# Two fused blocks on eight cores: the crop in 18 tiles of its own, its covariance product between units, and staging by four tiles

**Trace summary.** One profiled execution on the slowest core, in us unless ns is written; L12 is line 12 of the kernel. 1 busy time (PEld: TensorE's weight loads), 2 busy tenths in 40 slices (PEclk: granted clock), 3 DMA queues, 4 the chain that ended last, 5 costly groups with the idle time before them and its releaser, 6 DMA issues.

```text
span 225.1 us, 3692 instructions; the slowest of 8 cores (220.5 to 225.1 us)
## 1 busy us (share of the span) xinstructions
PE 201.1 (89%) x1468; PEld 141.9 (63%) x1468; DVE 166.3 (74%) x299; ACT 102.4 (45%) x153; POOL 41.4 (18%) x48
## 2 busy tenths in 40 slices
PE   2778969999999869987999199999999999999991
PEld 2334423444445757523759078899998888888881
DVE  4579959999922988798917956666667999995451
ACT  4345536756702594699909457778652000000000
POOL 2000000000000101100000101000007999996000
PEclk9999996999999999999999769999999999999999
DMA  7999599999999940000040699999996999999995
GB/s 175 272 314 333 209 316 325 346 330 298 208 206 191 188 120 3 0 1 0 3 93 0 125 180 210 208 204 154 225 166 124 371 337 343 336 347 340 352 361 205
DMA packets 62817, 47.95 MB, mean 213 GB/s; under 512 B 55632, under 2 KB 56144, under 8 KB 61136
## 3 DMA queue, kind: packets, MB, share of 16 engines
q1 hardware_dynamic: 60928, 40.90, 72.9%
q10 hardware_dynamic: 1872, 6.82, 8.7%
HBM read 17.30 MB, written 16.78 MB: 151 GB/s over the span
## 4 chain that ended last, share of the span: by engine, by line
PE 51%; DVE 8%; ACT 5%; issue 1%; DVEq 0%
PE TP L824 15%; PE G L824 8%; PE ROW L824 6%; PE X L824 4%; PE G L841 4%; PE MAT L824 4%; ACT parts L371 2%; DVE kept L498 2%; PE COL L849 2%; PE X L841 2%; ACT kept L429 2%; PE G L957 2%; PE G L958 1%; DVE parts L660 1%; PE ROW L855 1%; DVE kept L658 1%
## 5 line engine op out<-in xcount | busy, mean ns | idle before, releaser
L895 PE MATMUL G<-parts 128*128 128x512 f16 x96 | 37.7, 393 | 1.5 <-DVE parts L550 1.5
L371 ACT ACTIVATE parts<-xs 128x1024 f16<-128x1024 f32 x24 | 24.5, 1052 | 22.4 <-DMA xs<-in_x 19.8
L550 DVE TENSOR_TENSOR parts<-xs,parts 128x1024 f16<-128x1024 f32 x24 | 28.4, 1219 | 7.8 <-ACT parts L371 7.8
L896 PE MATMUL G<-parts 128*128 128x384 f16 x96 | 32.1, 335 | 0.0
L371 ACT ACTIVATE kept<-xs 128x512 f16<-128x512 f32 (+1 forms) x44 | 28.4, 701 | 7.2 <-DMA xs<-kept 3.6
L498 DVE TENSOR_TENSOR kept<-xs,kept 128x512 f16<-128x512 f32 x36 | 23.0, 687 | 4.4 <-ACT kept L371 3.8
L365 POOL TENSOR_TENSOR xs<-xs,kept 128x512 f32<-128x512 f32 x14 | 17.8, 1271 | 29.6 <-ACT xs L371 29.6
L824 PE MATMUL TP<-wsp,xs 128*128 128x256 f16 x180 | 21.8, 272 | 0.0
L895 PEld LDWEIGHTS G<-parts 128*128 128x128 f16 x96 | 9.6, 100 | 15.6 <-issue 4.6
L824 PEld LDWEIGHTS TP<-wsp,xs 128*128 128x128 f16 x180 | 17.6, 99 | 2.6
L824 PE MATMUL G<-wf,xs 128*128 128x256 f16 x156 | 18.2, 273 | 0.0
(11 more groups left out here) (241 smaller groups left out, 342.3 us busy)
## 6 DMA issues: line engine op xcount, KB each, us to landing
xs<-in_x SPq DMA_DIRECT2D x13, 1024.0 KB, 22.6
out<-xs SPq DMA_DIRECT2D x18, 512.0 KB, 7.8
out<-xs ACTq DMA_DIRECT2D x13, 512.0 KB, 8.5
xs<-in_x SPq DMA_DIRECT2D x6, 512.0 KB, 8.7
kept<-in_L_conv_w SPq DMA_DIRECT2D x2, 256.0 KB, 3.6
out<-xs SPq DMA_DIRECT2D x2, 256.0 KB, 3.4
xs<-kept SPq DMA_TRANSPOSE x26, 5.1
b1c<-in_L_conv_b SPq DMA_DIRECT2D x1, 1.0 KB, 20.3
```

What stands on the lines that cost most here:

```text
L371: copy = lambda o, i: nc.scalar.activation(o, i, ACT.Copy)
L550: tt(half_of(gr)[:, :, C:2 * C], x_g, half_of(gr)[:, :, 0:C], ALU.subtract).then_inc(l_done, 1)
L895: mm(G0[:, :], h[:, 0:P], h, **io)
L896: last = mm(G1[:, 0:3 * P], h[:, P:C], h[:, P:2 * C], **io)
```

**Old kernel.**

| measure | value |
|---|---|
| median of 3 runs | 227.3 us (226.24 to 244.1) |
| span of the profiled execution, slowest core | 225.1 us |
| spans of the eight cores | 220.5 to 225.1 us |
| mean granted TensorE clock, by core | 0.977 to 0.992 |
| TensorE matmul busy | 201.1 us (89%) |
| VectorE busy | 166.3 us (74%) |
| ScalarE busy | 102.4 us (45%) |
| GpSimd busy | 41.4 us (18%) |
| DMA transposes | 26, median 5.1 us from issue to landing |

**Task.**

```python
def gn(v):                       # 32 groups of 8 channels, over all positions
    return (v - mean(v)) / sqrt(var(v) + 1e-5)

# layer 0: channel attention of one image, q = gn(x) as (16384, 256)
s = q.T @ q                      # (256, 256) Gram matrix
x = x + gamma * (q @ softmax(s)) + q

# layer 1: second-order gate
y = gn(x)
xs = y[40:88, 40:88, :].reshape(256, 2304)   # flat reshape: a row is 9 positions x 256 channels
cov = xs @ I_hat @ xs.T                      # centred covariance, (256, 256)
A = cov / trace(cov)
ZY = 0.5 * (3 * I - A); Y = A @ ZY; Z = ZY
for _ in range(3):
    ZY = 0.5 * (3 * I - Z @ Y); Y = Y @ ZY; Z = ZY @ Z
r = 0.5 * Y @ (3 * I - Z @ Y) * sqrt(trace(cov))
g = mean(r, axis=-1)                         # 256 values
g = sigmoid(w2 @ relu(w1 @ g + b1) + b2)     # only the middle taps of the 3x3 convolutions matter
out = x + g * y
```

**Change tried.** The image is laid out anew. Above and below the crop a partition holds 40 consecutive positions; beside it there are six blocks of five tiles; the crop's 48x48 positions have 18 tiles of their own, as two halves of nine planes, loaded in eight pieces. With nine consecutive positions on a partition, each plane is one column block of the reshaped crop. There are nine units of up to 512 columns instead of twelve, read and written in contiguous blocks, and the column sum is a running sum on VectorE that TensorE finishes. The planes' Gram products stand between the units. An S step now splits four tiles, and between the units there are none; the covariance stages keep one, every second half of the Newton steps has two, the others one. Early steps go from 26 to 25, late pairs from 38 to 39. The channel sums of the first pass are made for two groups at a time.

```diff
+TOP, SIDES, CROPPED, BOTTOM = 0, 40, 70, 88
+EDGE = BOTTOM - CROPPED
+PLANES = EDGE // 2
+ROWS = 3
+BLOCK = 5
+SIDE_BLOCKS = [(SIDES + BLOCK * i, i // 2, i % 2) for i in range(2 * ROWS)]
+
+
+PIECES = [(0, 0, 5, 0, 0, 0, 9), (0, 80, 3, 1, 6, 0, 9),
+          (1, 0, 5, 2, 3, 0, 9), (1, 80, 1, 1, 33, 0, 9),
+          (1, 96, 1, 0, 45, 0, 3), (1, 96, 1, 1, 0, 3, 6), (1, 112, 1, 1, 42, 0, 6), (1, 112, 1, 2, 0, 6, 3)]
+HALF_PIECES = [[p for p in PIECES if p[0] == f] for f in range(2)]
...
+KEPT = range(17, 17 + KEEP)
+
+RING_PAIRS = list(range(56, 64))
+T_PAIRS = [0, 1, 2, 3]
+STAGED = [AG * g for g in range(2, 17)] + [100, 104, 108]
+STAGED_OF = {t // 2 + i: s for s, t in enumerate(STAGED) for i in range(2)}
 STAGES = 4
-
-
-DVE_SUMS = tuple(range(1, 25, 2))
+EARLY_PAIRS = T_PAIRS + RING_PAIRS + [44, 45] + [46, 47] + list(range(35, 44))
...
+LATE_PAIRS = [48, 49] + list(range(4, 35)) + list(range(50, 56))
+DVE_EARLY = 11
+
+DVE_SUMS = (2, 5, 8, 11, 14, 15, 18, 19, 22, 23, 26, 27)
 PE_SUMS = tuple(g for g in range(GROUPS) if g not in DVE_SUMS)
+PE_BATCHES = [PE_SUMS[i:i + 2] for i in range(0, len(PE_SUMS), 2)]
...
-UNIT_ROWS = 9
-UNITS = [(r, min(UNIT_ROWS, CROP - r)) for r in range(0, CROP, UNIT_ROWS)]
-CROPMM = [(u, m) for u in range(len(UNITS)) for m in range(KB)]
+UNITS = [(m, 2 * i, 2) for i in range(PLANES // 2) for m in range(KB)] + [(None, PLANES - 1, 1)]
...
-CHAIN = [("asm", "RRRRRR", GRAM_BANKS), ("rank", "RRTT", MAX_BANKS), ("max", "TT", MAX_BANKS), ("sw", "E", TP_BANKS),
-         ("crop", "SSEEE", CROP_BANKS), ("cov", "SSSSEE", TP_BANKS), ("casm", "SSSSEE", COV_BANKS), ("norm", "SS", ROOT_BANKS)]
-CHAIN += [(f"n{i}", "SSE", ROOT_BANKS) for i in range(6)] + [(f"v{i}", "SSE", ROOT_BANKS) for i in range(4)]
-CHAIN += [("w1", "SSEE", ROOT_BANKS), ("w2", "SSEE", ROOT_BANKS), ("gate", "EE", ROOT_BANKS), ("last", "EE", ROOT_BANKS)]
+CHAIN = [("asm", "RRRRRR", GRAM_BANKS), ("rank", "RRTT", GRAM_BANKS), ("max", "TT", GRAM_BANKS), ("sw", "S", TP_BANKS),
+         ("c2", "E", TP_BANKS),
+         ("crop", "E", TP_BANKS), ("cov", "SE", TP_BANKS), ("casm", "EEE", COV_BANKS), ("norm", "SE", ROOT_BANKS)]
+CHAIN += [(f"n{i}", "SSE" if i % 2 else "SE", ROOT_BANKS) for i in range(6)] + [(f"v{i}", "SE", ROOT_BANKS) for i in range(4)]
+CHAIN += [("w1", "SEE", ROOT_BANKS), ("w2", "SEE", ROOT_BANKS), ("gate", "EE", ROOT_BANKS), ("last", "EE", ROOT_BANKS)]
...
-        crop_banks = [X0, G0, G1]
+        crop_banks = [X0, COL, MAT]
...
+        def crop_parts(k, a, j, n):
+
+            return part(k, a)[:, CROPPED:CROPPED + EDGE, :].rearrange("p (f j) c -> p j f c", f=2)[:, j:j + n]
...
+        def in_dram(t, t0, n):
+
+            tokens = t.rearrange("b h w c -> (b h w) c")
+            for first, rows in ((TOP, tokens[0:CR0 * W_, :]), (BOTTOM, tokens[(CR0 + CROP) * W_:N, :])):
+                if first <= t0 < first + CR0:
+                    return rows.rearrange("(p t) c -> p t c", t=CR0)[:, t0 - first:t0 - first + n, :]
+            _, s, side = SIDE_BLOCKS[(t0 - SIDES) // BLOCK]
+            w0 = side * (CR0 + CROP)
+            return t[0, CR0:CR0 + CROP, w0:w0 + CR0, :].rearrange("(a s) (g t) c -> s a g (t c)", s=ROWS, t=BLOCK)[s]
...
+        def piece(t, p):
+
+            f, p0, nb, s, w0, j0, nj = p
+            rows = t[0, CR0:CR0 + CROP, CR0 + w0:CR0 + w0 + nb * nj, :].rearrange("(a s) (b j) c -> s a b (j c)", s=ROWS, b=nb)[s]
+            j0 += CROPPED + PLANES * f
+            return rows, xs[p0:p0 + 16 * nb, j0:j0 + nj, :].rearrange("p j c -> p (j c)")
...
-            for i, (u, m) in enumerate(CROPMM):
-                row, rows = UNITS[u]
-                n, c_0, cn = rows * CROP, row * CROP // NJ, rows * CROP // NJ
+            for i, (m, j, n) in enumerate(UNITS):
                 act.wait_ge(crop_ps, i + 1)
                 if i >= CB:
 
-                    act.wait_ge(gl_done, i - CB + 1)
                     act.wait_ge(gs_done, i - CB + 1)
-                nc.scalar.activation(g32[:, i % CB, 0:n].rearrange("p (h w) -> p h w", h=rows),
-                                     crop_banks[i % CB][:, 0:n].rearrange("p (w h) -> p h w", h=rows), ACT.Identity,
-                                     bias=nb1[:, m:m + 1], scale=r1col[:, m:m + 1]).then_inc(g32_done, 1)
+                if m is None:
+                    for m in range(KB):
+                        last = nc.scalar.activation(g32[:, i % CB, m * C:(m + 1) * C], crop_banks[i % CB][:, m * C:(m + 1) * C],
+                                                    ACT.Identity, bias=nb1[:, m:m + 1], scale=r1col[:, m:m + 1])
+                    last.then_inc(g32_done, 1)
+                else:
+                    nc.scalar.activation(g32[:, i % CB, :], crop_banks[i % CB][:, :], ACT.Identity, bias=nb1[:, m:m + 1],
+                                         scale=r1col[:, m:m + 1]).then_inc(g32_done, 1)
                 act.wait_ge(g32_done, i + 1)
-                copy(ghl[:, m, :, 0, c_0:c_0 + cn],
-                     g32[:, i % CB, 0:n].rearrange("p (c j) -> p j c", j=NJ)).then_inc(gh_done, 1)
+                copy(unit_parts(i, 0), g32[:, i % CB, :].rearrange("p (b c) -> p b c", b=2)).then_inc(gh_done, 1)
+                if f"c{i}" in STEPS:
+                    fill(f"c{i}")
...
-            dve.wait_ge(e["shw"], 1)
-            v.reduce_sum(gst1[:, 0, :], groups(ROW[:, C:2 * C]), AX.X).then_inc(e["shw_read"], 1)
-            fill("max")
+            dve.wait_ge(e["rows"], 1)
+            v.reduce_sum(gst1[:, 0, :], groups(ROW[:, C:2 * C]), AX.X)
+            for last in row_to_column(mwcol, ROW[:, 0:C]):
+                link(last)
...
+            fill("max")
+            fill("sw")
             dve.wait_ge(r_done, len(RING_PAIRS))
 
-            for i, (u, m) in enumerate(CROPMM):
-                row, rows = UNITS[u]
-                c_0, cn = row * CROP // NJ, rows * CROP // NJ
-                g = g32[:, i % CB, 0:rows * CROP].rearrange("p (c j) -> p c j", j=NJ)
-                dve.wait_ge(g32_done, i + 1)
-                v.reduce_sum(gsum[:, m, c_0:c_0 + cn], g, AX.X).then_inc(gs_done, 1)
+            for i in range(len(UNITS)):
+                g = g32[:, i % CB, :]
                 dve.wait_ge(gh_done, i + 1)
-                tt(ghl[:, m, :, 1, c_0:c_0 + cn], g.rearrange("p c j -> p j c"), ghl[:, m, :, 0, c_0:c_0 + cn],
-                   ALU.subtract).then_inc(gl_done, 1)
+                tt(unit_parts(i, 1), g.rearrange("p (b c) -> p b c", b=2), unit_parts(i, 0), ALU.subtract).then_inc(gl_done, 1)
+                if i:
+                    dve.wait_ge(gs_done, i)
+                    tt(gsum[:, :], gsum[:, :], g, ALU.add).then_inc(gs_done, 1)
+                else:
+                    cp(gsum[:, :], g).then_inc(gs_done, 1)
+                if f"c{i}" in STEPS:
+                    fill(f"c{i}")
...
-            for gr in range(GROUPS):
-                pe.wait_ge(l_done, gr + 1)
-                if gr in PE_SUMS:
+            def channel_sums(batch):
+
+                for gr in batch:
                     for t in range(AG):
                         last = mm(ROW[QUADRANT * t:QUADRANT * (t + 1), :], ones16[:, :], half_of(gr)[:, t, :],
                                   start=(gr == PE_SUMS[0]), stop=(gr == PE_SUMS[-1]))
-                    if gr == PE_SUMS[-1]:
-                        last.then_inc(e["psum_done"], 1)
+                return last
+
+            for gr in range(GROUPS):
+                pe.wait_ge(l_done, gr + 1)
                 for t in range(AG):
                     h = half_of(gr)[:, t, :]
                     io = dict(start=(gr == 0 and t == 0), stop=(gr == GROUPS - 1 and t == AG - 1))
                     mm(G0[:, :], h[:, 0:P], h, **io)
                     last = mm(G1[:, 0:3 * P], h[:, P:C], h[:, P:2 * C], **io)
+                for batch in PE_BATCHES:
+                    if gr == batch[0]:
+                        pe.wait_ge(l_done, batch[1] + 1)
+                        sums = channel_sums(batch)
+                        if batch is PE_BATCHES[-1]:
+                            sums.then_inc(e["psum_done"], 1)
+                        else:
+                            last = sums
                 last.then_inc(gram_read if gr + 1 < GROUPS else e["gram"], 1)
...
+            row_of(ROW[:, 0:C], lambda k: stat[:, 0, k, :], lambda k: Wm[:, k, :])
+            row_of(ROW[:, C:2 * C], lambda k: stat[:, 1, k, :], lambda k: Wm[:, k, :]).then_inc(e["rows"], 1)
+
+            def crop_unit(i):
+                m, j, n = UNITS[i]
                 if i >= CB:
                     pe.wait_ge(g32_done, i - CB + 1)
                 terms = [(k, w, a) for k in range(KB) for w, a in ((0, 0), (1, 0), (0, 1))]
-                for j, (k, w, a) in enumerate(terms):
-                    src = part(k, a)[:, CR0:CR0 + CROP, CR0 + row:CR0 + row + rows]
-                    last = mm(ps, wsp[:, k, w, m * P:(m + 1) * P], src, start=(j == 0), stop=(j + 1 == len(terms)))
```

(160 more changed lines are left out.)

61 lines of the change are left out of this document (24 added, 37 removed).

**Predicted.** The prediction took TensorE as the limit before the crop and, after the change, in the crop stage and to the end: 2 + 7 + 2 + 1.5 - 1.3 = 11.2 us off 227.3 us, so 216 us, range 212 to 221 us.

**Outcome.** Change in run time: +5.6%.

| measure | before | after |
|---|---|---|
| median of 4 runs | 227.28 us (226.24 to 244.1) | 239.67 us (238.53 to 242.9) |
| ratio of after to before | | 1.056, 95% interval 1.049 to 1.063 |
| spans of the eight cores | 220.5 to 225.1 us | 231.1 to 240.9 us |
| mean granted clock, by core | 0.977 to 0.992 | 0.919 to 0.975 |

The account below looks back on a forecast made before the run.

Parts of the forecast that it names:

- The step that failed first: Gram stage before the crop: TensorE sets the pace; batching two groups' channel sums saves 0.2 us per batch, 2 us in all.
- way to the other side: Newton phase onward: 15 transfers, not 12, delay ScalarE's copies; small crop pieces slow transfers; 13 us lost, 229 us; slower 0.03.
- The crop stage, 7 us less: Crop stage: nine contiguous units with Gram filling TensorE's gaps, some 22 us from 88.5 us, ending near 111.5 us, 7 us earlier.
- Fewer staging steps ahead of Newton, 2 us: Ahead of the Newton operands: one double-size staging step replaces eight holding VectorE 4.81 us; three early products fill in; 2 us off.
- a first Newton product at full speed, 1.5 us: First Newton product: 3.76 us where a later one takes 1.73 us; with TensorE hardly idle before it, 1.5 us back.
- The second step that failed: After the first Newton product: TensorE is full to the end, with the filling products staying.
- One more late pair, 1.3 us: Late products, after Newton: one late pair is added, costing 1.31 us.

**Why the prediction was wrong.**

The kernel took 239.67 us against 227.28 us before; the forecast was 216 us, range 212 to 221.

**The main cause is how the 48 tiles of the crop and its sides are loaded and stored.** With those tiles moved from and to consecutive positions, all partitions at once, and everything else of the change in place, the kernel took 227.31 us, a ratio of 1.000 (0.996 to 1.004) to the kernel before: 12.4 us less than the changed kernel, its whole loss. With the loads alone it took 234.16 us, or 231.09 us in blocks of eight tiles. (The crop tiles then hold other positions of the image than the reference's crop, so these are measurements with the same work and not kernels to use.) That the kernel then only equals the one before has a second cause, crowded DMA transposes in the Newton phase, told below.

- *The step that failed first: that TensorE sets the pace in the Gram stage, so that shorter channel sums make it end 2 us earlier.* The shorter sums came (0.61 us for eight matmuls, where four took 0.40 us). But the forecast took the loads to arrive as before. In the stretches in which the side blocks and crop pieces came in, the DMA engines were fully busy and moved 236 and 229 GB/s on the slowest core; the same tiles in blocks of eight from consecutive positions came at 332 and 341 GB/s. TensorE waited (on that core it was busy 7.11 of the 13 us from 44 to 57 us), its granted clock was 0.8 in those stretches, and the last Gram matmul came at 77.85 us instead of 69.05 us (medians of the cores). With blocks of eight it came at 68.05 us, so that 1 us of the forecast 2 us is the most that showed. The low clock is not the root: on core 5 it stayed at 1.00 from 27 to 52 us, TensorE was busy 7.26 of the last 12 us of these, and its last Gram matmul came at 75.4 us, against 71.1 us on that core before. The prediction had slow small pieces only in its way to the other side, which it gave 229 us and little weight: 0.03 for a kernel slower by over 2%.
- *The stores were not in the sum.* The tail behind the last late addition grew from 4.45 to 7.9 us. With loads from consecutive positions but scattered stores it was 9.2 us, with consecutive stores too 3.65 us.
- *The crop stage, 7 us less from nine contiguous units and the Gram products between them.* Right: from the last Gram matmul of the first pass to the last of the covariance, 46.5 us became 39.5 us. On the slowest core the units, the Gram products and the fillers took 21.8 us with TensorE never idle, where some 22 us were forecast.
- *Fewer staging steps ahead of Newton, 2 us, and a first Newton product at full speed, 1.5 us.* The first brought 1.5 us (10.9 to 9.4 us). The product itself took 1.97 us instead of 3.76 us on the slowest cores, so that gain of 1.8 us was there too, and was lost in what follows.
- *The second step that failed: that TensorE is full from Newton on.* From the first Newton matmul to the gate's addition it took 42.0 us instead of 33.5 us. Its six half steps hold nine staging steps of four tiles, each with a DMA transpose of 4.6 to 4.8 us, where they had six such transfers; of the others three instead of six come ahead of them. The DMA engines, busy 0.97 of the time from 131 to 154 us at 177 GB/s (before, 200 GB/s from 129 to 152 us), fall behind. ScalarE waits for a free slot (6.7 us in all on the slowest core from 118 to 172 us, where the same core waited 3.8 us before), VectorE waits for ScalarE's split before it turns to the vector, and TensorE idles 2.3 us. Then its granted clock is 0.50, 1.2 of 2.4 GHz, for the next 15 us, and an early product takes 2.58 us instead of 1.31 us:

```profile
131.00:154.00 23.00, 20.73 (x142) 17.76 (x142) 15.24 (x20) 16.62 (x27) 1.29 (x2) 1.00 0.97 177
149.00:154.00 5.00, 2.73 (x26) 2.31 (x24) 2.69 (x4) 2.61 (x4) 0.00 (x0) 1.00 1.14 212
154.00:169.00 15.00, 15.00 (x76) 12.51 (x76) 7.38 (x15) 7.06 (x9) 0.00 (x0) 0.50 1.16 192
```

  (Core 4 of the changed kernel, windows: busy times of PE, PEld, DVE, ACT and POOL, then granted clock, DMA share, GB/s.) From 147 to 170 us the granted clock was 0.63 on cores 0 and 1, whose stretch took 42.0 and 42.1 us, and 0.85 on cores 2 and 5, with 38.9 and 39.0 us: by this comparison some 3 us are the clock's. With three of the steps moved ahead of Newton, undisturbed cores took 31.6 to 33.8 us. The mechanism was named in the forecast as the way to the other side, but as a wait of ScalarE alone; the products at half clock behind such a wait were left out.
- *One more late pair, 1.3 us.* Right: 48.5 to 49.8 us.

The sum of the seven differences, 8.8 - 7.0 - 1.5 + 8.5 + 0 + 1.3 + 3.4, is 13.5 us, near the 12.4 us by which the medians of the runs differ. With consecutive transfers and the three steps moved, the kernel took 223.25 us (0.988, 0.979 to 0.997): the gain in the crop stage is real, and it is the transfers and the crowding that hid it. The 216 us were not reached even so. The last Gram matmul then came at 70.9 us, 1.85 us later than before the change and not 2 us earlier, and on the slowest core TensorE still idled 2.8 us for a vector; its Newton stretch took 37.6 us, against 31.8 us on the quickest.

The Trainium skill, "DMA: Bandwidth & Descriptors", section "Rules for kernel authors", asks for 128 partitions and at least 1 MiB in a transfer, and for one transfer over 128 partitions in place of two to disjoint halves of them. This case agrees in direction: six blocks of 640 KB, and two halves in eight pieces of 48 to 720 KB, came in stretches at 236 and 229 GB/s, blocks of 1 MB over all partitions at 332 to 341 GB/s. But six blocks of 640 KB over all 128 partitions from consecutive positions came at 325 GB/s, and with them and two transfers for the crop tiles the last Gram matmul was only 2.45 us later than with blocks of 1 MB. So the side blocks were slow with neither a small partition count nor a small size to blame; what differed in them was the addresses.

The side blocks (all partitions, but eight runs of 5 KB out of every third row) and the crop pieces (16 to 80 partitions) share the loss about evenly. Against the run with loads of the same tiles from consecutive positions, ScalarE began the last group fed by side blocks alone 3.7 us later (40.3 and 36.6 us, medians of the cores), and the group that waits for the second half of the crop tiles 7.7 us later (51.8 and 44.1 us). What stays open is what in the side blocks' addresses does it, whether the crop pieces queued behind them had a part in it, and how much of the crop's part is due to small transfers, to partial partitions and to addresses: each was only changed with the others.

**What to carry to other kernels.**

A new layout is also a new set of transfers: price every load and store of it by a rate that a trace shows for that shape, above all where loads feed TensorE and stores set the end. Where filling work needs a DMA, compare its transfers per stretch with what the DMA engines have been seen to take there, and keep it from piling up just ahead of a short serial chain. A wait of 2 to 3 us that reaches TensorE has to be priced with the slow products behind it.

**What the runs showed that was not expected.**

- DMA engines that were fully busy moved 236 or 325 GB/s for blocks of the same size (640 KB) over the same 128 partitions, with scattered and with consecutive addresses in memory: the busy share (1.03 and 1.02) doesn't show it, only the rate does.
- One idle time of 2.3 us on TensorE was followed by 15 us at a granted clock of 0.50; with consecutive transfers and one staging step moved from the last half step to the gate, 2.42 us of waiting were followed by products of 2.72 us instead of 1.47 us.
- With consecutive transfers and three steps moved, nearly the same total wait of ScalarE for transposes (7.6 and 6.9 us) went with a Newton stretch of 37.6 us on one core and 32.3 us on another of the same execution: whether it reaches TensorE decides.
- Three more staging steps, each 1.2 us on VectorE, between the last covariance matmul and the first of Newton lengthened that stretch by 1.0 us only (9.4 to 10.4 us).
